# A routed expert layer: the router's logits chunk by chunk, two hidden steps inside the routing chain

## The diff under test

The logits of a chunk are computed behind that chunk's turning, in another PSUM bank. The differences `xl` of chunks 0 and 1 are computed inside the channel mix's last norm, those of chunks 2 and 3 behind the choice of experts. The hidden parts of steps 0 and 1 are both placed between the logits and the counting matmuls, and the `hl` of step 0 inside VectorE's routing chain. The output part of step 0 then comes straight behind the counting matmuls. The gate's first chunk is turned behind the output part of step 1, and its bias matmuls stand ahead of the output part of step 2; the other chunks of the gate and of the bias follow in steps 3 to 7. The turning of the next stage's weights moves from step 4 to step 8.

```diff
@@ channel_mix, vector
             if phase == 5:
+                if c == NC - 1:
+                    beside_last(dve)          # route's low_first
                 dve.wait_ge(rs_ready, c + 1)
@@ route
-    logit_ps = pb[:, 6, 0:NT * E].rearrange("p (t e) -> p t e", e=E)
-    within_ps = pb[:, 5, 0:E * TOPK * NT]
-    total_ps = pb[:, 5, 256:256 + E * TOPK * NT]
+    logit_ps = pb[:, 5, 0:NT * E].rearrange("p (t e) -> p t e", e=E)
+    within_ps = pb[:, 6, 0:E * TOPK * NT]
+    total_ps = pb[:, 6, 256:256 + E * TOPK * NT]
@@ route, scalar
-        following.begin_scalar(act)
+        following.hidden_scalar(act, 0)
+        following.hidden_scalar(act, 1)
         act.wait_ge(gap_ready, 1)
...
+    def low_tokens(dve, c):
+        cols = slice(c * CH, (c + 1) * CH)
+        dve.wait_ge(xh_ready, c + 1)
+        nc.vector.tensor_tensor(g.xl[:, cols], xT[:, cols], g.xh[:, cols], ALU.subtract).then_inc(xl_ready, 1)
+
+    def low_first(dve):
+        low_tokens(dve, 0)
+        low_tokens(dve, 1)
@@ route, vector
-        for c in range(NC):
-            cols = slice(c * CH, (c + 1) * CH)
-            dve.wait_ge(xh_ready, c + 1)
-            nc.vector.tensor_tensor(g.xl[:, cols], xT[:, cols], g.xh[:, cols], ALU.subtract).then_inc(xl_ready, 1)
         dve.wait_ge(consts_ready, 6)
-        dve.wait_ge(logit_ready, 1)
+        dve.wait_ge(logit_ready, NC)
...
                 src = rest
+                following.low_vector(dve, 0, range(2))
...
         dve.sem_inc(onehot_ready, 1)
+        following.low_vector(dve, 0, range(2, HC))
+        low_tokens(dve, 2)
+        low_tokens(dve, 3)
         dve.wait_ge(counts_ready, 1)
@@ route, tensor
-        pe.wait_ge(w_in, 32)
-        for t in range(NT):
-            pe.wait_ge(xT_ready, t // TPC + 1)
-            last = nc.tensor.matmul(logit_ps[:, t, :], xT[:, t * P:(t + 1) * P], w_g[:, :], start=True, stop=True)
-        last.then_inc(logit_ready, 1)
+        def logits(c):
+            if c == 0:
+                pe.wait_ge(w_in, 32)
+                pe.wait_ge(before.val_used, NC - 1)
+            pe.wait_ge(xT_ready, c + 1)
+            for t in range(c * TPC, (c + 1) * TPC):
+                last = nc.tensor.matmul(logit_ps[:, t, :], xT[:, t * P:(t + 1) * P], w_g[:, :], start=True, stop=True)
+            last.then_inc(logit_ready, 1)
+
+        turn(0)
+        turn(1)
+        logits(0)
+        logits(1)
+        turn(2)
         pe.wait_ge(xl_ready, 1)
-        following.begin_tensor(pe)
+        following.hidden_tensor(pe, 0, range(1))
+        logits(2)
+        turn(3)
+        following.hidden_tensor(pe, 0, range(1, 2))
+        logits(3)
+        following.hidden_tensor(pe, 0, range(2, HC))
+        following.hidden_tensor(pe, 1, range(HC))
         pe.wait_ge(consts_ready, 6)
         pe.wait_ge(onehot_ready, 1)
+        pe.wait_ge(before.val_used, NC)
@@ route, beside_tensor (q is the step, part 0 ahead of its output part, part 1 behind it)
-        if part == 0 and q == 0:
+        if (q, part) == (1, 1):
             turn_gate(pe, 0)
-        if part == 1 and q < NC:
-            bias(pe, q)
-            if q < NC - 1:
-                turn_gate(pe, q + 1)
+        if (q, part) == (2, 0):
+            bias(pe, 0)
+        if part == 1 and 4 <= q < NC + 3:
+            bias(pe, q - 3)
+        if part == 1 and 3 <= q < NC + 2:
+            turn_gate(pe, q - 2)
@@ route, beside_scalar
-        if part == 0 and q == 0:
+        if (q, part) == (1, 0):
             take_gate(act, 0)
-        if part == 1 and q < NC - 1:
-            take_gate(act, q + 1)
+        if part == 1 and 3 <= q < NC + 2:
+            take_gate(act, q - 2)
@@ route, beside_vector
-        if part == 0 and q < NC:
-            take_bias(dve, q)
+        if (q, part) == (0, 0):
+            take_bias(dve, 0)
+        if part == 0 and 5 <= q < NC + 4:
+            take_bias(dve, q - 4)
@@ experts, tensor and scalar (begin_tensor and begin_scalar are gone)
         for q in range(STEPS):
-            if q < STEPS - 1:
+            if 1 <= q < STEPS - 1:
                 hidden_tensor(pe, q + 1)
@@ experts, vector
-        low_vector(dve, 0)
         for q in range(STEPS):
             if q < STEPS - 1:
                 low_vector(dve, q + 1)
             beside(dve, q, 0)
             out_vector(dve, q)
@@ layer0_rest, vector
-                if q == 5:
+                if q == 8:
                     pj.take_weights(dve, pb[:, 6, :], pb[:, 7, :])
@@ layer0_rest, tensor
-                if (q, part) == (4, 1):
+                if (q, part) == (8, 0):
                     pe.wait_ge(ro.bias_used, NC)
                     pe.wait_ge(ro.gT_ready, NC)
                     pj.turn_weights(pe, pb[:, 6, :], pb[:, 7, :])
```

More of the change, by code:

```diff
@@ L402, in channel_mix @@
     val_ready = sem("cm_val_ready")
-    val_used = sem("cm_val_used")
+    stage.val_used = val_used = sem("cm_val_used")
     vare_ready = sem("cm_vare_ready")
@@ L452, in scalar, with vector @@
                 nc.scalar.activation(th[:, c % 2, :], r_ps, ACT.Tanh, scale=0.5).then_inc(th_ready, 1)
-    def vector(dve):
+    def vector(dve, beside_last):
         link = chain(dve, dve_step)
@@ L690, in tensor, with turn @@
     def tensor(pe):
-        for c in range(NC):
+        def turn(c):
             pe.wait_ge(before.normed, c + 1)
@@ L742, in beside_tensor @@
     def beside_tensor(pe, q, part):
-        if part == 0 and q == 0:
+        if (q, part) == (1, 1):
             turn_gate(pe, 0)
-        if part == 1 and q < NC:
-            bias(pe, q)
-            if q < NC - 1:
-                turn_gate(pe, q + 1)
+        if (q, part) == (2, 0):
[4 more added lines that the diff above has]
+            turn_gate(pe, q - 2)
     def beside_scalar(act, q, part):
-        if part == 0 and q == 0:
+        if (q, part) == (1, 0):
             take_gate(act, 0)
-        if part == 1 and q < NC - 1:
-            take_gate(act, q + 1)
+        if part == 1 and 3 <= q < NC + 2:
+            take_gate(act, q - 2)
     def beside_vector(dve, q, part):
-        if part == 0 and q < NC:
-            take_bias(dve, q)
+        if (q, part) == (0, 0):
+            take_bias(dve, 0)
+        if part == 0 and 5 <= q < NC + 4:
+            take_bias(dve, q - 4)
+    stage.low_first = low_first
     stage.gT_ready = gT_ready
@@ L797, in experts, with hidden_tensor @@
     stage.out_used = out_used = sem("ex_out_used")
-    def hidden_tensor(pe, q):
+    def hidden_tensor(pe, q, parts=range(HC)):
         c, e = q // E, q % E
         x = slice(c * CH, (c + 1) * CH)
-        for k in range(HC):
+        for k in parts:
             n = q * HC + k
@@ L823, in out_tensor @@
         last.then_inc(out_ready, 1)
-    def begin_tensor(pe):
-        hidden_tensor(pe, 0)
     def tensor(pe, beside):
         for q in range(STEPS):
-            if q < STEPS - 1:
+            if 1 <= q < STEPS - 1:
                 hidden_tensor(pe, q + 1)
@@ L837, in hidden_scalar @@
         e = q % E
+        if q == 0:
+            act.wait_ge(g.cols_ready, 1)
         if q >= 2:
@@ L848, in hidden_scalar @@
                                  bias=b1).then_inc(hh_ready, 1)
-    def begin_scalar(act):
-        act.wait_ge(g.cols_ready, 1)
-        hidden_scalar(act, 0)
     def scalar(act, beside):
         for q in range(STEPS):
-            if q < STEPS - 1:
+            if 1 <= q < STEPS - 1:
                 hidden_scalar(act, q + 1)
@@ L859, in scalar, with low_vector @@
             beside(act, q, 1)
-    def low_vector(dve, q):
-        for k in range(HC):
+    def low_vector(dve, q, parts=range(HC)):
+        for k in parts:
             dve.wait_ge(hh_ready, q * HC + k + 1)
@@ L885, in vector @@
             beside(dve, q, 1)
-    stage.begin_scalar = begin_scalar
-    stage.begin_tensor = begin_tensor
+    stage.hidden_tensor, stage.hidden_scalar, stage.low_vector = hidden_tensor, hidden_scalar, low_vector
     stage.scalar = scalar
@@ L944, in _ @@
             pb = g.pb
-            cm.vector(dve)
+            cm.vector(dve, ro.low_first)
             ro.vector(dve)
```

## The computation

```python
def _L0_ffn_ref(x, wg, w1, b1, w2, b2):
    E, K, CAP_FACTOR = 8, 2, 1.0
    ...
    capacity = int(CAP_FACTOR * K * N // E)
    xt = x.reshape(N, M)
    logits = xt @ wg
    scores = jax.nn.softmax(logits, axis=-1)
    topv, topi = jax.lax.top_k(scores, K)
    topv = topv / jnp.sum(topv, axis=-1, keepdims=True)
    masks = jax.nn.one_hot(topi.T, E, dtype=jnp.int32)
    flat = masks.reshape(K * N, E)
    locs = jnp.cumsum(flat, axis=0) - 1
    pos = jnp.sum(locs * flat, axis=-1).reshape(K, N).T
    valid = pos < capacity
    gate = topv * valid.astype(topv.dtype)
    ...
    h = jax.nn.relu(jnp.einsum('ecm,emh->ech', disp, w1) + b1[:, None, :])
    y = jnp.einsum('ech,ehm->ecm', h, w2) + b2[:, None, :]
    out = jnp.sum(gate[..., None] * y[topi, pos_c], axis=1)
    return out.reshape(B, S, M)
```

## The kernel as it stood

| what | value |
|---|---|
| time, median of 3 runs | 883.46 us (883.13 to 883.49) |
| the profiled execution's own time | 883.16 us |
| its span in the profile | 881.4 us |
| TensorE matmul busy | 752.0 us (85%) |
| TensorE weight load busy | 376.0 us (43%) |
| ScalarE busy | 598.9 us (68%) |
| VectorE busy | 560.0 us (64%) |
| GpSimd busy | 73.8 us (8%) |
| granted TensorE clock, mean | 0.94 |

### Profiler output for the unedited kernel

One profiled execution on the slowest core, in us unless ns is written; L12 is line 12 of the kernel. 1 busy time (PEld: TensorE's weight loads), 2 busy tenths in 40 slices (PEclk: granted clock), 3 DMA queues, 4 the chain that ended last, 5 costly groups with the idle time before them and its releaser, 6 DMA issues.

```text
span 881.4 us, 15125 instructions
## 1 busy us (share of the span) xinstructions
PE 752.0 (85%) x5283; PEld 376.0 (43%) x5283; DVE 560.0 (64%) x1186; ACT 598.9 (68%) x929; POOL 73.8 (8%) x75
## 2 busy tenths in 40 slices
PE   3541686899999989798998699888999999999996
PEld 1211465577777666332232122222444444444442
DVE  1998697667787898534554223342766777776775
ACT  5322432578898886799998799999565555565553
POOL 2415314000010100100000000000000000000000
PEclk9665797799999999999999799999999999999999
DMA  7000000000000000211011101000000000000000
GB/s 236 16 0 27 1 1 7 0 1 2 2 1 2 2 1 1 73 36 37 1 37 36 39 1 38 1 1 1 1 0 1 1 12 1 1 13 1 1 13 13
DMA packets 18108, 14.49 MB, mean 16 GB/s; under 512 B 1094, under 2 KB 14841, under 8 KB 18041
## 3 DMA queue, kind: packets, MB, share of 16 engines
q1 hardware_dynamic: 18040, 13.60, 5.2%
HBM read 12.55 MB, written 1.05 MB: 15 GB/s over the span
## 4 chain that ended last, share of the span: by engine, by line
PE 32%; ACT 14%; issue 10%; DVE 3%; POOL 0%; DVEq 0%; POOLq 0%; ACTq 0%
ACT ex_scores L1643 13%; PE pb L2117 13%; PE pb L2103 7%; PE pb L1781 5%; PE pb L1755 3%; PE pb L1383 2%; DVE fd_hl L2050 1%; PE pb L1739 1%; PE pb L1275 1%; DVE fd_stats L1937 0%; DVE moe L2042 0%; ACT ex_scores L2019 0%; DVE moe L1947 0%; DVE w1l L1672 0%; DVE x L1666 0%
## 5 line engine op out<-in xcount | busy, mean ns | idle before, releaser
L1643 ACT ACTIVATE ex_scores<-pb 128x1024 f32<-128x1024 f32 x256 | 239.0, 1066 | 20.1 <-PE pb L1755 18.0
L2019 ACT ACTIVATE ex_scores<-pb 128x512 f32<-128x512 f32 x128 | 76.4, 597 | 107.0 <-PE pb L2117 107.0
L1781 PE MATMUL pb<-ex_scores,va 128*32 128x512 f32 x1024 | 137.7, 611 | 0.4 <-ACT ex_scores L1643 0.4
L2057 DVE SCALAR_TENSOR_TENSOR ex_scores<-pb,ex_scores 128x512 f32<-128x512 f32 x128 | 88.5, 691 | 74.1 <-PE pb L2117 60.8
L846 ACT ACTIVATE h<-pb,cols 128x512 f32<-128x512 f32 x128 | 89.6, 700 | 40.1 <-issue 17.4
L864 DVE TENSOR_TENSOR hl<-h,hh 128x512 f16<-128x512 f32 x128 | 87.4, 706 | 32.4 <-ACT hh L847 31.5
L2117 PE MATMUL pb<-xh,w1h 128*128 128x512 f16 x256 | 97.0, 379 | 0.0
L2117 PE MATMUL pb<-xl,w1h 128*128 128x512 f16 x256 | 97.0, 379 | 0.0
L2117 PE MATMUL pb<-xh,w1l 128*128 128x512 f16 x256 | 97.0, 379 | 0.0
L1755 PE MATMUL pb<-qT,kT 32*128 32x512 f32 x512 | 66.1, 504 | 30.3 <-ACT ex_scores L1643 22.7
L821 PE MATMUL pb<-w0h,hh 128*128 128x128 f16 x512 | 89.7, 222 | 2.2 <-DVE hl L864 2.2
(11 more groups left out here) (268 smaller groups left out, 1085.0 us busy)
## 6 DMA issues: line engine op xcount, KB each, us to landing
raw<-in_L_ffn_w_dram SPq DMA_DIRECT2D x16, 256.0 KB, 5.7
at_raw<-in_L_ffn_Wg_dram SPq DMA_DIRECT2D x8, 256.0 KB, 2.7
at_raw<-in_L_ffn_Wu_dram SPq DMA_DIRECT2D x8, 256.0 KB, 3.2
at_raw<-in_L_ffn_Wd_dram SPq DMA_DIRECT2D x8, 256.0 KB, 3.9
x<-in_L_attn_x_dram SPq DMA_DIRECT2D x4, 256.0 KB, 3.2
out_dram<-moe SPq DMA_DIRECT2D x4, 256.0 KB, 2.3
w_k<-in_L_attn_W_key_dram SPq DMA_DIRECT2D x1, 256.0 KB, 2.8
w_v<-in_L_attn_W_value_dram SPq DMA_DIRECT2D x1, 256.0 KB, 3.2
```

What stands on the lines that cost most here:

```text
L1643: nc.scalar.activation(ex[:, u % EXB, 2 * pair:2 * pair + 2, :], slot(n), ACT.Exp).then_inc(exp_done, 1)
L1781: last = nc.tensor.matmul(pv_bank(half)[h * AUG:(h + 1) * AUG, :], va[:, G % 2, kt, h, :], ex[:, u % EXB, h, :], start=(kt == 0), stop=(kt ...
L2057: nc.vector.scalar_tensor_tensor(out=h32[:, k % 2, :], in0=up_ps(k), scalar=1.0 / W_SCALE, in1=silu[:, k % 2, :], op0=ALU.mult, op1=ALU.mu ...
```

## Expected

Routing chain bounds up to 166 us, TensorE behind it; the lead, less the new wait and 3.5 us of deferred work, leaves 0.8 us faster to 1.3 us slower: 883.0 us, no change, within 880.2 to 885.4.

## On the chip

The kernel now needs 0.62% more time.

The changed kernel takes 889.75 us (888.32 to 891.46), the kernel before in the same sittings 883.52 us (883.13 to 886.06): a ratio of 1.0062, 95% interval 1.0049 to 1.0075. It is slower, by about 0.6%.

A forecast was written before the change was run, and what follows sets the result against it.

The forecast's parts named there:

- Routing up to the gate: Up to 166 us: logits end near 151 instead of 154 us, VectorE gives that back, gate still near 163.6 us.
- Lead and new wait at step 2: From 166.3 us: about 5.3 us ahead at full clock, then TensorE idles about 4.6 us ahead of output step 2.
- The deferred gate and bias work: Still to do after output step 3 starts: about 3.5 us more, leaving 0.8 us faster to 1.3 us slower.
- The forecast case for slower: Both waits drop the clock, moved weight turning makes TensorE wait in step 9: about 885.5 us; chance of slower 0.23.

## Looking back

### Why the prediction was wrong

The prediction said no change, 883.0 us with 885.4 as the upper end; the measured time is 889.75 us, against 883.52 before. The main cause is an order on VectorE that the prediction did not look at: the bias matmuls of chunks 2 and 3 (in steps 5 and 6) wait for the bias addition of the chunk before, since all chunks share one PSUM bank, and in the changed kernel this addition stands in the very same step, behind the next step's four differences. With only the additions of chunks 1 to 3 moved half a step earlier, the kernel took 882.98 us, 6.8 us less.

- **Routing up to the gate: right to a microsecond.** The prediction had the logits done near 151 us and the gate near 163.6 us, as before, since VectorE's chain takes up the differences. The profile shows the first top-two operation at 150.1 us and the gate at 161.3 to 161.6 us, in a trace that stood 1.2 us earlier from the start; on the earlier trace's time scale the gate is done at 162.8 us.
- **Lead and new wait at step 2: right in size.** Forecast were about 4.6 us of waiting ahead of output step 2, the lower clock behind it (4.9 us for that output part), and output step 3 at 185.3 to 187.4 us. The wait was 4.35 us, the output part took 5.1 us (175.77 to 180.87) at a granted clock of 0.50, and step 3 started at 183.54 us, or 184.8 on the earlier trace's time scale, half a microsecond ahead of the forecast. With step 2's differences moved ahead of the first bias addition this wait fell to 2.04 us and the kernel took 886.24 us, 3.5 us less, of which 3.2 us stand ahead of output step 3. It was still 2.7 us slower than the kernel before, so this wait is not the main cause.
- **The deferred gate and bias work: this step failed.** It was put at 3.5 us of plain TensorE work. From output step 3 to output step 8 the changed kernel took 38.45 us (183.54 to 221.99), the kernel before 28.51 (189.65 to 218.16): 9.9 us more, so 6.4 us beyond the work. The trace itemises 6.2 of them: pauses of 1.67 and 1.21 us that end with the bias addition, 1.1 and 1.7 us in two hidden parts that took 3.7 and 4.3 instead of 2.6 us at a lower clock (0.76 and 0.66 in their stretches), and 0.5 us in the bias matmuls and the gate turning next to the first pause. Before, a step lay between an addition and the bias matmuls that wait for it, and these never waited. With only the additions of chunks 1 to 3 half a step earlier the same stretch took 32.16 us, 3.65 more than before: then the deferred work does cost what it was put at. With the late bias schedule and weight turning alone put into the kernel before, it took 888.85 us, with pauses of 1.67 us in steps 5 and 6: this part alone makes 5.3 us of loss.
- **The forecast case for slower: right side, wrong reason.** It was put at 885.5 us, from both early waits at the lower clock and from a wait on the moved weight turning. Of these two waits only the one ahead of output step 2 cost the clock. Behind the wait ahead of output step 1 (2.08 us) the 48 matmuls took 2.69 us at a clock of 1.00, and the moved weight turning showed no wait.
- **What the rest of the change is worth.** With both orders on VectorE changed (the additions of chunks 1 to 3 half a step earlier, step 2's differences ahead of the first addition) the kernel took 879.93 us, a ratio to before of 0.9956 (0.9943 to 0.9968). So the rest of the change gains 3.6 us, although TensorE still waits 2.08 and 2.04 us ahead of output steps 1 and 2 in that trace.
- **What stays open.** Of the profiled difference of 7.0 us (span), minus 1.2 lie ahead of the change, 5.0 up to output step 8, and 3.2 later, in code that is the same. Of these, 1.6 us come from the matmuls behind a pause of 2.08 us ahead of output step 29, and 1.5 us from those behind a pause of 2.06 us that ends at 597.98 us (granted clock 0.50 from 344.9 to 348 us and 0.61 from 598 to 606 us). In the kernel before, the clock stayed at 1.00 behind the same two pauses, of 2.09 and 2.07 us. Why it fell in one trace and not in the other is not known; no run was made on that.

The Trainium skill, "TensorE: Matmul & The Clock Gate", Part 1 (the HAM clock gate), says that the throttled clock is the default and activity releases it. The traces agree: after the pause of 4.35 us the granted clock was 0.50 (176 to 181 us), and back at 1.00 (181 to 190 us) behind 5 us of dense matmuls.

### What to carry to other kernels

When work that only one buffer carries is spread over later steps, check each pair "free the buffer" and "fill it again" in the program orders of both engines: here an addition and the matmuls that wait for it came to stand in the same step, and 3.5 us of deferred work took 9.9. Work that follows the main flow at a distance wants at least a step between them; moving the addition half a step, with nothing else changed, won 6.8 us. And a pause of TensorE is to be counted with the matmuls behind it: 2.9 us of pauses brought 3.3 us of slower matmuls.

### What the runs showed of the hardware beyond that

**The same pause does not always cost the clock.** In the kernel before with only the late bias schedule and weight turning put in, the clock stayed at 1.00 behind the first pause of 1.67 us (hidden step 7 took 2.6 us) and fell behind the second (hidden step 8 took 4.3 us). In the changed kernel it fell behind the first as well. Behind the wait of 2.08 us ahead of output step 1, that output part took 2.69 us in the changed kernel and 4.30 us in the one with the early bias additions. Ahead of output step 29 the same four matmuls behind a pause of 2.08 or 2.09 us took 0.63 us in the kernel before and 1.09 us in the changed one, and so did four others behind a pause of 2.06 or 2.07 us later on. Timeline of the changed kernel:

```profile
344.91 1.09 PE L1409 MATMUL pb<-ident,qs 128*128 128x128 f32 x4 [2.08 <-DVE qs L1355]
...
597.98 1.09 PE L1995 MATMUL pb<-ident,x 128*128 128x128 f32 x4 [2.06 <-DVE x L1983]
```

So an estimate of one pause has to leave both cases open. The Trainium skill, "TensorE: Matmul & The Clock Gate", Part 1 (the HAM clock gate), calls the number of slow matmuls at a kernel's start run-variable; with one trace for each kernel, no run here shows whether one kernel's pauses vary so from run to run.

**VectorE and GpSimd were slower side by side.** The two differences of the tokens that the change puts beside a GpSimd product took 3.22 us (the first of them 2.61), where one takes 0.69 us alone, and the product took 2.64 us, where the shortest of its kind took 2.11:

```profile
141.76 3.22 DVE L647 TENSOR_TENSOR xl<-xT,xh 128x512 f16<-128x512 f32 x2
...
141.79 2.64 POOL L86 TENSOR_TENSOR w0l<-raw,w0h 128x1024 f16<-128x1024 f32 x1
```

The last chunk was turned 0.9 us later for it, counted from the first chunk's turning (9.85 instead of 8.95 us). In the kernel before that norm itself stood beside the product and took 3.18 us, where it takes 1.10 us in the changed kernel. The Trainium skill, "GPSIMD Engine Reference", in its table of TRN2 values, says that GpSimd shares its SBUF interfaces with VectorE and contends with VectorE instructions that have two SBUF inputs; these differences have two, and the trace agrees.
